# Eight chained layers: the layer norm of the next stage computed at the end of the stage in front of it

### Which function is being tuned?

```python
x = x + tanh(g_xattn[0]) * quantized_product(layernorm(x), ctx)      # setup stage
x = x + tanh(g_ffn[0])   * lora_experts(layernorm(x))
x = x + tanh(g_xattn[1]) * attention_1(layernorm(x), ctx)            # 32 heads of 128, 8 KV heads
x = x + tanh(g_ffn[1])   * sparse_rows(layernorm(x))
x = x + tanh(g_xattn[2]) * attention_2(layernorm(x), ctx, mask)      # rotated, masked
x = x + tanh(g_ffn[2])   * gated_lora(layernorm(x))
x = x + tanh(g_xattn[3]) * attention_3(layernorm(x), ctx)            # 16 heads of 96, 4 KV heads
x = x + tanh(g_ffn[3])   * routed_experts(layernorm(x))
# attention: the latents are the queries; keys and values come of [context, latents] (1 and 3)
# or of the context alone (2); softmax(q k^T / sqrt(d)) v, then the output product
```

### What was edited?

Each stage is given two layer norms: its own, which is already in `x_normed` when the stage begins, and the following one. Behind each addition to the last tiles of `x` VectorE takes the statistics of the tile before; GpSimd makes the deviations at the end of its stream; VectorE writes all four tiles of `x_normed`, and only then comes the barrier. The turn stays in the next stage. The edit at the end of the setup stage, shown below, is made in the same form in the first three feed-forward stages. In the attentions it moves from piece 8 to piece 4, VectorE takes the low parts in an earlier slot (3 in the place of 4, and 2 in the second attention), and the two sets of output weights change places, since one of them shares memory with `x_normed`.

```diff
     def wait_stats(self, eng, k):
...
+    def vector_stats(self, dve, t):
+        c = self.c
+        if t < NT:
+            dve.bn_stats(c.stats[:, t, :], c.x[:, t, :]).then_inc(self.stats_done, 1)
+        if t:
+            self.wait_stats(dve, self.STATS[t - 1])
+            dve.bn_aggr(c.meanvar[:, t - 1, :], c.stats[:, t - 1, :]).then_inc(self.stats_done, 1)
+
+    def vector_scale(self, dve):
         self.wait_stats(dve, 2 * NT)
         for t in range(NT):
             self.wait_rstd(dve, 2 * t + 2)
             dve.tensor_scalar(c.xn[:, t, :], c.x[:, t, :], c.meanvar[:, t, 0:1], c.rstd[:, t:t + 1],
                               ALU.subtract, ALU.mult).then_inc(self.normed, 1)
+
+    def vector_added(self, dve, t):
+        if t:
+            dve.wait_ge(self.added, self.added_before + t)
+            self.vector_stats(dve, t - 1)
+        if t == NT:
+            self.vector_stats(dve, NT)
+            self.vector_scale(dve)
...
                     dve.scalar_tensor_tensor(c.x[:, t, :], tmp[:, t, :], gss[:, 0:1], c.x[:, t, :],
-                                             ALU.mult, ALU.add)
+                                             ALU.mult, ALU.add).then_inc(following.added, 1)
+                    following.vector_added(dve, t)
+                following.vector_added(dve, NT)
...
     def pe_next_piece(self, pe, p, ln):
+        if p == 4:
+            ln.tensor_turn(pe)
         if p == 4 * 2:
-            ln.tensor_turn(pe)
             ln.wait_parts(pe)
         self.pe_piece(pe, p)
...
-    def dve_add(self, dve, q, h):
+    def dve_add(self, dve, q, h, following):
...
+        if q >= self.Q - NT and h == GROUP - 1:
+            self.wait(dve, self.x_done, self.adds(q, h))
+            following.vector_stats(dve, t)
...
-    def vector(self, dve, ln):
-        ln.vector_norm(dve)
+    def vector(self, dve, ln, following):
...
+        following.vector_stats(dve, NT)
+        following.vector_scale(dve)
...
-    def gpsimd(self, pool, ln):
-        ln.gpsimd(pool)
+    def gpsimd(self, pool):
...
-        self.ln_slot = 4 - self.LEAD
+        self.ln_slot = self.block_slots[0] + 1 - self.LEAD
...
-              [w[0:HD, h, :] for w in self.wos[q // 4 % 2]], h == 0 or q < self.SCALED,
+              [w[0:HD, h, :] for w in self.wos[(self.G - 1 - q // 4) % 2]], h == 0 or q < self.SCALED,
...
                 def _(pool):
-                    self.gpsimd(pool, ln)
+                    self.gpsimd(pool)
+                    following.gpsimd(pool)
...
+        lns = [LayerNorm(core, i > 0, i in (1, 2, 4, 6)) for i in range(8)]
```

More of the change, by code:

```diff
@@ L53, in __init__ @@
         self.norms = self.turns = self.chained = 0
+        self.streamed = 0
         self.chain_done = self.sem("chain_done")
@@ L84, with __init__ @@
 class LayerNorm:
-    def __init__(self, core, turn=True):
+    def __init__(self, core, turn=True, streamed=False):
         self.c, self.n, self.turns = core, core.norms, core.turns
@@ L96, in __init__ @@
             core.ln_sems = [core.sem(f"ln_{s}") for s in (
-                "stats_done", "rstd_done", "normed", "turned", "hi_done", "lo_done")]
-        self.stats_done, self.rstd_done, self.normed, self.turned, self.hi_done, self.lo_done = core.ln_sems
+                "stats_done", "rstd_done", "normed", "turned", "hi_done", "lo_done", "added")]
+        self.stats_done, self.rstd_done, self.normed, self.turned, self.hi_done, self.lo_done, self.added = \
+            core.ln_sems
+        self.added_before = NT * core.streamed
+        core.streamed += streamed
     def wait_stats(self, eng, k):
@@ L120 @@
     AGGR = [2 * t + 3 for t in range(NT - 1)] + [2 * NT]
-    def vector_norm(self, dve):
+    def vector_stats(self, dve, t):
         c = self.c
[L124 to L129, removed]
+        if t < NT:
[5 more added lines that the diff above has]
+        c = self.c
         self.wait_stats(dve, 2 * NT)
@@ L134, in vector_norm @@
                               ALU.subtract, ALU.mult).then_inc(self.normed, 1)
+    def vector_norm(self, dve):
+        for t in range(NT + 1):
+            self.vector_stats(dve, t)
+        self.vector_scale(dve)
[5 more added lines that the diff above has]
+            self.vector_stats(dve, NT)
+            self.vector_scale(dve)
     def gpsimd(self, pool):
@@ L170, in wait_parts, with setup_and_quant_product @@
         self.wait_lo(eng, DC)
-def setup_and_quant_product(nc, core, a, ctxT_raw):
+def setup_and_quant_product(nc, core, a, ctxT_raw, ln, following):
     c = core
     KT = SC // P
-    ln = LayerNorm(c, turn=False)
     loaded_x, loaded_small, loaded_ctxT = (c.sem(n) for n in ("loaded_x", "loaded_small", "loaded_ctxT"))
@@ L769, in act_split_wo @@
         heads = slice(2 * part, 2 * part + 2)
-        act.activation(self.wos[r % 2][0][0:self.HD, heads, :], self.wo_raw[0:self.HD, heads, :], ACT.Copy)\
+        act.activation(self.wos[(self.G - 1 - r) % 2][0][0:self.HD, heads, :], self.wo_raw[0:self.HD, heads, :], ACT.Copy)\
            .then_inc(self.wo_hi, 1)
@@ L980, in vector @@
             for q, h in late[1:] if s % 4 == 0 and not self.rope else late:
-                self.dve_add(dve, q, h)
+                self.dve_add(dve, q, h, following)
             if 0 <= s < self.U:
@@ L1026, in pool_split_wo @@
         self.wait(pool, self.wo_hi, 2 * r + part + 1)
-        high, low = (w[0:self.HD, heads, :] for w in self.wos[r % 2])
+        high, low = (w[0:self.HD, heads, :] for w in self.wos[(self.G - 1 - r) % 2])
         pool.tensor_tensor(low, self.wo_raw[0:self.HD, heads, :], high, ALU.subtract).then_inc(self.wo_lo, 1)
@@ L1144, in first_lo, with run @@
             self.pool_split_qkv(pool, 0, part)
-    def run(self, w_o, extra):
-        c, HD, KB, ln = self.c, self.HD, self.KB, LayerNorm(self.c)
+    def run(self, w_o, extra, ln, following):
+        c, HD, KB = self.c, self.HD, self.KB
         self.w_o = w_o
-        self.ln_slot = 4 - self.LEAD
+        self.ln_slot = self.block_slots[0] + 1 - self.LEAD
         with ExitStack() as st:
@@ L1203, in _ @@
                 def _(dve):
-                    self.vector(dve, ln)
+                    self.vector(dve, ln, following)
                 @block.tensor
@@ L1240, in wait, with lora_experts @@
         pe.wait_ge(self.lo_done, i + 1)
-def lora_experts(nc, core, a, after, ctxT_raw):
+def lora_experts(nc, core, a, after, ctxT_raw, ln, following):
     c, E, R, K = core, 8, 64, 128
     ctxT_hi, ctxT_lo = c.sem("ctxT_hi_done"), c.sem("ctxT_lo_done")
-    ln = LayerNorm(c)
     S = lambda n: c.sem(f"l0f_{n}")
@@ L1374, in _, with sparse_rows @@
                     last.then_inc(out_done, 1)
-def sparse_rows(nc, core, a, after):
+def sparse_rows(nc, core, a, after, ln, following):
     c, F, SP_, RANK = core, 1792, 32, 16
     BL, M = F // SP_, F // P
-    ln = LayerNorm(c)
     S = lambda n: c.sem(f"l1f_{n}")
@@ L1544, in _, with gated_lora @@
                         last.then_inc(out_used, 1)
-def gated_lora(nc, core, a, after):
+def gated_lora(nc, core, a, after, ln, following):
     c, E, R = core, 4, 8
     G = E * R + E
-    ln = LayerNorm(c)
     S = lambda n: c.sem(f"l2f_{n}")
@@ L1655, in _, with routed_experts @@
                     last.then_inc(out_done, 1)
-def routed_experts(nc, core, a):
+def routed_experts(nc, core, a, ln):
     c, E, M = core, 3, D // P
     VIS = int(SQ * 0.3)
-    ln = LayerNorm(c)
     S = lambda n: c.sem(f"l3f_{n}")
@@ L1924, in build @@
             ctxT_raw = core.sb("context_T_raw", [P, DC, NB * SC], ctx=st)
-            setup_and_quant_product(nc, core, a, ctxT_raw)
-            lora_experts(nc, core, a, l1x, ctxT_raw)
-        l1x.run(a["l1_wo"], {"qw": a["l1_qw"], "kw": a["l1_kw"]})
+            setup_and_quant_product(nc, core, a, ctxT_raw, *lns[0:2])
+            lora_experts(nc, core, a, l1x, ctxT_raw, *lns[1:3])
+        l1x.run(a["l1_wo"], {"qw": a["l1_qw"], "kw": a["l1_kw"]}, *lns[2:4])
         l2x = Attention(core, "l2x", 4, 8, 128, False, a["l2_qkv"], rope=True)
-        sparse_rows(nc, core, a, l2x)
-        l2x.run(a["l2_wo"], {n: a[n] for n in ("k_cos", "k_sin", "q_cos", "q_sin", "mask")})
+        sparse_rows(nc, core, a, l2x, *lns[3:5])
+        l2x.run(a["l2_wo"], {n: a[n] for n in ("k_cos", "k_sin", "q_cos", "q_sin", "mask")}, *lns[4:6])
         l3x = Attention(core, "l3x", 6, 4, 96, True, a["l3_qkv"])
-        gated_lora(nc, core, a, l3x)
-        l3x.run(a["l3_wo"], {})
-        routed_experts(nc, core, a)
+        gated_lora(nc, core, a, l3x, *lns[5:7])
+        l3x.run(a["l3_wo"], {}, *lns[6:8])
+        routed_experts(nc, core, a, lns[7])
         store(nc, core, out)
```

### Where does the old version spend its time?

One profiled execution on the slowest core, in us unless ns is written; L12 is line 12 of the kernel. 1 busy time (PEld: TensorE's weight loads), 2 busy tenths in 40 slices (PEclk: granted clock), 3 DMA queues, 4 the chain that ended last, 5 costly groups with the idle time before them and its releaser, 6 DMA issues. The chain is left out here.

```text
span 1712.3 us, 27568 instructions
## 1 busy us (share of the span) xinstructions
PE 1551.4 (91%) x9560; PEld 929.5 (54%) x9560; DVE 1192.2 (70%) x2211; ACT 1085.3 (63%) x1934; POOL 999.1 (58%) x693
## 2 busy tenths in 40 slices
PE   3998999999999997888989999999976899999778
PEld 1475666666666643344545555555423777675333
DVE  7447778778787787764567776777744577779763
ACT  3368877778778773432487778777852476667261
POOL 2647867758677573443476667666542275656161
PEclk8999999999999999899999999999998999999888
DMA  5115646456464455502145454544441176565520
GB/s 212 37 53 127 157 84 158 109 128 152 89 158 104 98 126 108 199 0 91 47 112 140 116 134 104 136 115 99 103 97 62 47 155 132 109 123 119 148 86 25
DMA packets 245754, 188.30 MB, mean 110 GB/s; under 512 B 23744, under 2 KB 237120, under 8 KB 238320
## 3 DMA queue, kind: packets, MB, share of 16 engines
q1 hardware_dynamic: 236768, 146.17, 36.9%
q10 hardware_dynamic: 8848, 40.37, 7.4%
HBM read 76.35 MB, written 1.05 MB: 45 GB/s over the span
## 5 line engine op out<-in xcount | busy, mean ns | idle before, releaser
L1017 POOL TENSOR_TENSOR l1x_probs<-l1x_exp,l1x_probs 128x768 bf16<-128x768 f32 x128 | 233.3, 1826 | 97.4 <-ACT l1x_probs L726 97.3
L1017 POOL TENSOR_TENSOR l2x_probs<-l2x_exp,l2x_probs 128x512 bf16<-128x512 f32 x128 | 164.0, 1282 | 81.0 <-ACT l2x_probs L726 80.6
L718 ACT ACTIVATE l1x_exp<-psum,l1x_exp_bias,l1x_q_scale 128x768 f32<-128x768 f32 x128 | 126.5, 988 | 114.6 <-DVE l1x_exp_bias L908 113.4
L31 PE MATMUL psum<-round_weights_hi,context_T_hi 128*128 128x256 bf16 (+1 forms) x640 | 172.8, 270 | 11.7 <-PEq L1570 6.1
L1022 POOL TENSOR_TENSOR round_weights_lo<-round_weights,round_weights_hi 128x1024 bf16<-128x1024 f32 (+1 forms) x60 | 124.2, 2074 | 92.6 <-ACT round_weights_hi L759 92.6
L32 PE MATMUL psum<-round_weights_lo,context_T_hi 128*128 128x256 bf16 (+1 forms) x640 | 172.7, 270 | 0.0
L33 PE MATMUL psum<-round_weights_hi,context_T_lo 128*128 128x256 bf16 (+1 forms) x640 | 172.6, 270 | 0.0
L1017 POOL TENSOR_TENSOR l3x_probs<-l3x_exp,l3x_probs 128x768 bf16<-128x768 f32 x64 | 116.2, 1823 | 61.5 <-ACT l3x_probs L726 61.4
L718 ACT ACTIVATE l2x_exp<-l2x_exp,l2x_exp_bias 128x512 f32<-128x512 f32 x128 | 92.0, 719 | 89.2 <-DVE l2x_exp_bias L900 88.4
L726 ACT ACTIVATE l1x_probs<-l1x_exp 128x768 bf16<-128x768 f32 x128 | 136.7, 1068 | 1.0
L906 DVE TENSOR_REDUCE l1x_score_max<-psum 128x1 f32<-128x768 f32 x128 | 121.8, 952 | 11.8 <-PE psum L33 11.8
(11 more groups left out here) (387 smaller groups left out, 4763.7 us busy)
## 6 DMA issues: line engine op xcount, KB each, us to landing
l1x_pT<-l1x_prob_blocks SPq DMA_DIRECT2D x504, 96.0 KB, 2.3
l2x_pT<-l2x_prob_blocks SPq DMA_DIRECT2D x504, 64.0 KB, 2.0
l3x_pT<-l3x_prob_blocks SPq DMA_DIRECT2D x248, 96.0 KB, 2.3
round_weights<-l_qkv_dram ACTq DMA_DIRECT2D x12, 1536.0 KB, 6.8
l1x_wo_raw<-l_wo_dram ACTq DMA_DIRECT2D x7, 1024.0 KB, 4.8
l2x_wo_raw<-l_wo_dram ACTq DMA_DIRECT2D x7, 1024.0 KB, 5.6
round_weights<-l_qkv_dram SPq DMA_DIRECT2D x4, 1536.0 KB, 9.9
l3f_w_raw<-l_w_dram SPq DMA_DIRECT2D x6, 1024.0 KB, 12.4
```

Source lines behind the costliest of these rows:

```text
L31: pe.matmul(out, lh, rh, start=first, stop=False)
L718: act.activation(E[:], E[:] if self.rope else c.ps[:, lo:hi], ACT.Exp, bias=self.bias[:, i:i + 1], scale=scale, accum_out=self.sums[:, i:i ...
L1017: pool.tensor_tensor(low, self.E[u % 3][:], high, ALU.subtract).then_inc(self.p_lo, 1)
```

### What were the times without the change?

| | before |
|---|---|
| median of 3 runs | 1715.87 us |
| the profiled execution, its own time | 1714.09 us |
| its span in the profile | 1712.3 us |
| granted TensorE clock, mean | 0.962 |
| TensorE busy | 1551.4 us (91%) |
| VectorE busy | 1192.2 us (70%) |
| ScalarE busy | 1085.3 us (63%) |
| GpSimd busy | 999.1 us (58%) |

### What did the forecast say?

TensorE bounds the kernel at large but idles at boundaries behind VectorE's additions and layer norm. Terms: 9.6 us lost, 6.5 saved, 4 of that given back, so 7 us slower: 1723 us, range 1713 to 1731.

### Faster or slower?

New time over old: 1.0126, so slower.

The changed kernel took 1737.38 us (median of 4), the kernel before 1716.34 us beside it: 21.0 us more, a ratio of 1.0126 with a 95% interval of 1.0106 to 1.0146. The forecast was 1723 us, with a range of 1713 to 1731.

What follows compares the result with a forecast made beforehand.

Steps and rivals of the forecast that it cites:

- The direction and the barrier's move: Whole kernel: 7 us slower, chance 0.66 of over 0.3% slower; barrier 3.3 us later after attentions, some 5.4 into the second.
- The attention entries: Feed-forward into attention: later context products or mask load lose 1.5, 4.4 and 3.7 us, 9.6 in all.
- 6.5 us saved by the earlier turn: Attention into feed-forward, three times: turn 7.3 us behind the last addition instead of 9.1, nearer 3 us saved in the first.
- 4 us "for the loads": Attention into feed-forward: 4 us taken off the saving because the barrier, and the weight loads with it, come 3.3 us later.
- "Nothing is gained": Setup into the first feed-forward stage: VectorE bounds the additions as well, so no gain was forecast.

### Why was the prediction wrong?

The main cause of the 21.0 us: the change moves the norm's tail ahead of the barrier, which then opens 3.9 to 4.9 us behind the last addition to x in the place of 0.3 to 0.7, at each of seven boundaries, and nearly everything that the next stage waits for, loads above all, begins at the barrier. With only the loads held back for the norm, and nothing else changed, the kernel lost 29.9 us; with only TensorE's context products held back, 12.6 us. At the setup boundary an experiment took the loss away, by one load issued early; at the other six the cause is argued from these two runs and the waits in the traces. In the profiled execution of the changed kernel, 24.7 us behind, some 20 us are of this kind and 4.9 us of another.

- **The direction and the barrier's move were right.** The forecast put the barrier 3.3 us later at the end of an attention and 5.4 to 5.6 us later where VectorE's additions are the limit. Behind the last addition it came 3.6 us later at an attention's end (3.9 us in the place of 0.3), and TensorE's idle time in front of the third attention grew by 5.8 us, from 6.10 to 11.91.
- **The attention entries were nearly right.** Forecast 1.5, 4.4 and 3.7 us lost, 9.6 in all, with the mask's load as the limit in the second and TensorE in the third. The traces show 2.5, 3.9 and 4.1 us, the statistics between the additions among them, 10.5 in all. TensorE is the limit in the third (6.2 us lost with its products held back, 0.3 with the loads). In the second the mask is only one of two: either of them held back by itself cost 4.4 to 4.9 us.
- **The step that failed: where an attention ends, 6.5 us saved by the earlier turn, less 4 us "for the loads", 2.5 us won.** With the norm ahead of the barrier only there, the kernel was 5.7 us slower (ratio 1.0034). The turn did end earlier against the last addition (7.3 us behind it was forecast; it was 7.1 to 7.4 at the three, 9.1 to 10.0 before, which makes 6.7 us), but weights and tables then ended later than it. At the routed experts VectorE could begin on the first weights at 1652.04, 10.3 us behind the barrier; it had been idle for them for 5.4 us, where it had not waited before, and TensorE's wait for their low parts grew from 2.1 to 7.9 us. At the sparse stage TensorE waited 6.3 us for a table of constants, where it had not waited before. The three stages lost 2.5 us, won 0.2 and lost 1.5, 3.8 lost in all, so that against the 6.5 us the later barrier took 10.3 us and not 4. I had put one round number on the loads without following any of them to its first reader.
- **The same step, at the setup stage.** "Nothing is gained" there should have been 4.1 us lost: ScalarE splits the weights in front of its copies of x and waited for them until 41.87 us instead of 37.33. With that one load issued in the stage in front, the first sum over x came at 42.34 us, against 46.70 with the change and 42.52 before, and 2.9 us of that reached the end of the stage. The Trainium skill, "DMA: Bandwidth & Descriptors", section "Rules for kernel authors", tells authors to issue a DMA early and to wait for it late; this kernel's loads are issued at the barrier and waited for at once, and the trace agrees: the 4.4 us are what that costs at this boundary when the barrier moves.
- **Not in the sum at all: 4.9 us inside the third attention,** where a VectorE instruction on four columns took 3.74 us in the place of 0.19 beside two GpSimd instructions. The lag grew by 0.5 us just in front of it, by 3.5 with it and by 0.9 some 8 us behind it. It came in the profiled execution; the changed kernel's four took 1738.8, 1736.0, 1739.0 and 1730.6 us, so that it may not be in all of them; a trace exists of the first only.

By the traces: 4.1 at the setup boundary, 10.5 into attentions, 5.2 out of them (1.0 and 0.3 of it in the additions inside two of them) and 4.9 by that instruction make the 24.7 us of the two profiled executions. The forecast had 0, 9.6, -2.5 and 0.

With the four normalizations put back behind the barrier and all else kept, 6.0 of the 21.0 us came back; the barrier was only 1.0 to 1.2 us sooner, since GpSimd's last two deviations then held it. What stays open: how much of the median is that one instruction, what the turn at piece 4 costs by itself, and what made three of the four executions with only the loads late 4 to 6 us longer than their profiled one.

### What carries over to other kernels?

Before work is moved ahead of a barrier, list what starts at the barrier (loads, weight splits, products that need nothing of the moved work) and follow each to its first reader: where such a load is what ends last, the barrier's delay is lost, however early the moved work is done. With the loads held back by some 5.7 us, four of the seven stages lost 3.9 to 6.1 us, the other three 0.3 to 2.4. The idle time of TensorE in front of the turn was no gain to be had where such a load ended at nearly the same time. If the norm is to go ahead, the loads have to go ahead too, into buffers of their own; that was worth 4.4 us at its first reader, and 2.9 us at the stage's end, at the one place where it was tried.

### What did the runs show of the hardware?

A small VectorE instruction stood still for as long as GpSimd worked. Third attention of the kernel before, VectorE and then GpSimd:

```profile
1389.30 0.19 DVE L934 TENSOR_SCALAR l3x_gate_over_sum<-l3x_exp_recip,gates 128x4 f32<-128x4 f32 x1
1389.40 0.68 DVE L882 TENSOR_TENSOR l3x_kT_lo<-psum,l3x_kT_hi 96x512 bf16<-96x512 f32 x1
...
1389.61 2.13 POOL L1028 TENSOR_TENSOR l3x_wo_lo<-l3x_wo_raw,l3x_wo_hi 96x1024 bf16<-96x1024 f32 x1 [1.25 <-ACT l3x_wo_hi L770]
```

and of the changed kernel:

```profile
1407.57 2.12 POOL L1054 TENSOR_TENSOR x_normed<-l3x_wo_raw,x_normed 96x1024 bf16<-96x1024 f32 x1 [1.25 <-ACT x_normed L792]
1409.66 1.80 POOL L1043 TENSOR_TENSOR l3x_probs<-l3x_exp,l3x_probs 128x768 bf16<-128x768 f32 x1
...
1407.74 3.74 DVE L956 TENSOR_SCALAR l3x_gate_over_sum<-l3x_exp_recip,gates 128x4 f32<-128x4 f32 x1
1411.39 0.68 DVE L904 TENSOR_TENSOR l3x_kT_lo<-psum,l3x_kT_hi 96x512 bf16<-96x512 f32 x1
```

Before, VectorE was 0.31 us ahead of GpSimd and took 0.19 us. After, it came 0.17 us behind it and ended at 1411.48, where GpSimd's second instruction ended (1411.46). The lag of the changed kernel grows by 4.9 us around it, 3.5 of them with the instruction itself, and stays.

The same instruction took 3.81 us in the profiled execution with the normalizations behind the barrier, and 3.88 us with TensorE late; those executions took 1732.69 and 1736.94 us, 5 to 8 us more than the other three of each kernel (1725.3 to 1727.8, and 1728.9 to 1729.6). Only these executions were profiled, and their granted clocks were a little lower too (0.955 and 0.954, against 0.956 to 0.960), so the 5 to 8 us are not shown to be all of this.

In each of the eight traces the order of the two engines decides: in the five in which VectorE began 0.20 to 0.51 us ahead of GpSimd the instruction took 0.19 us, in the three in which it came 0.03 to 0.17 us behind it took 3.74 to 3.88 us. So it is a matter of tenths of a microsecond, which a change upstream can turn either way.

The Trainium skill, "SBUF — State Buffer", section "SBUF: two separate sides", says that GpSimd and those VectorE instructions that run in a two-port mode, or read two inputs in SBUF beside a GpSimd instruction that reads there, share one pair of ports as an exclusive lock: the one that starts first has it for its whole instruction, and the other is blocked. The trace agrees, and shows the wait to last over two GpSimd instructions in a row. It does not always do so: in the last stage of the kernel before a VectorE instruction of 128x12, begun at 1645.89, ended at 1649.52, with the first of two GpSimd instructions in a row (1649.49). That the lock is the reason is read from these ends alone; no run took GpSimd's instructions away, and none shows in which mode the VectorE instruction ran.
